# First attention of a two-layer kernel: mask, row maximum and copy to SBUF in one VectorE operation per head, in place of mask matmuls and a VectorE reduction

**Profiler page.** The page is one execution under the profiler, slowest core; times in us unless marked ns, Lnnn a source line. Parts: engine busy times, 40 slices in busy tenths (PEclk is TensorE's granted clock), DMA queues, the critical chain, the costliest instruction groups (busy, mean ns, idle before and its releaser), DMA issues.

```text
span 1641.7 us, 32507 instructions
## 1 busy us (share of the span) xinstructions
PE 1459.5 (89%) x11178; PEld 871.2 (53%) x11178; DVE 1038.8 (63%) x2269; ACT 856.7 (52%) x1995; POOL 562.6 (34%) x737
## 2 busy tenths in 40 slices
PE   5889999999999868688999999998986999999997
PEld 3444444444444336355555555555545777777775
DVE  4766867668676649646556565565525677667665
ACT  4666666566666522145445454444544545555553
POOL 2655656556565514000000000000001555555555
PEclk9999999999999969559768787787877999999999
DMA  7100000000000000000000000000001000000000
GB/s 143 25 1 1 1 0 0 0 0 0 0 0 1 1 20 1 1 2 4 2 3 3 3 3 3 3 3 3 3 2 50 1 8 6 2 5 6 6 7 13
DMA packets 40258, 13.77 MB, mean 8 GB/s; under 512 B 23440, under 2 KB 39836, under 8 KB 40148
## 3 DMA queue, kind: packets, MB, share of 16 engines
q1 hardware_dynamic: 40148, 12.27, 3.3%
HBM read 9.64 MB, written 2.10 MB: 7 GB/s over the span
## 4 chain that ended last, share of the span: by engine, by line
PE 50%; issue 17%; DVE 16%; POOL 9%; ACT 4%; SPq 1%; DMA 1%; POOLq 0%; ACTq 0%; DVEq 0%
POOL act_lo L687 7%; PE proj_ps L1482 6%; PE proj_ps L1285 6%; PE unit_ps L1379 5%; PE unit_ps L1525 4%; PE proj_ps L1327 4%; PE proj_ps L1287 3%; PE proj_ps L1286 3%; PE unit_ps L1521 3%; DVE negmax L1051 2%; ACT probs L749 2%; DVE negmax L1166 2%; DVE delta L966 2%; PE score_ps L1525 2%; DVE qa L1130 1%
## 5 line engine op out<-in xcount | busy, mean ns | idle before, releaser
L629 POOL TENSOR_TENSOR on_diag<-probs,ident 128x256 f32<-128x256 f32 x256 | 186.7, 729 | 208.0 <-ACT probs L749 205.7
L749 ACT ACTIVATE probs<-unit_ps,negmax 128x128 f32<-128x128 f32 (+3 forms) x352 | 183.7, 533 | 77.0 <-DVE negmax L1051 75.9
L1166 DVE TENSOR_REDUCE negmax<-unit_ps 128x2 f32<-128x768 f32 (+3 forms) x160 | 132.3, 847 | 135.2 <-PE unit_ps L1525 135.2
L687 POOL TENSOR_TENSOR act_lo<-act_s,act_hi 128x512 fp32r<-128x512 f32 x128 | 164.1, 1289 | 144.7 <-ACT act_hi L884 144.5
L851 ACT ACTIVATE pt<-unit_ps 128x256 f32<-128x256 f32 (+1 forms) x192 | 114.4, 632 | 132.4 <-PE unit_ps L1525 129.9
L1051 DVE TENSOR_REDUCE negmax<-unit_ps 128x2 f32<-128x256 f32 (+3 forms) x176 | 141.8, 818 | 55.7 <-PE unit_ps L1379 50.5
L1379 PE MATMUL unit_ps<-k_all,q_all 64*128 64x128 f32 (+3 forms) x704 | 147.5, 497 | 0.0
L1238 DVE TENSOR_TENSOR act_f<-silu,unit_ps 128x512 f32<-128x512 f32 x144 | 97.5, 685 | 76.3 <-ACT silu L900 72.1
L1521 PE MATMUL unit_ps<-sub_bf 32*128 32x96 bf16 (+3 forms) x2816 | 114.7, 218 | 34.7 <-DVE qa L1130 26.3
L612 POOL TENSOR_TENSOR prstd<-pvar,power 128x4 f32<-128x4 f32 x32 | 32.3, 1009 | 329.3 <-DVE pvar L934 328.6
L900 ACT ACTIVATE silu<-unit_ps 128x512 f32<-128x512 f32 x144 | 85.2, 597 | 110.9 <-PE unit_ps L1287 104.4
(11 more groups left out here) (231 smaller groups left out, 3325.1 us busy)
## 6 DMA issues: line engine op xcount, KB each, us to landing
x<-in_L_attn_x SPq DMA_DIRECT2D x8, 256.0 KB, 4.6
out<-x SPq DMA_DIRECT2D x8, 256.0 KB, 2.3
qa<-negmax_rows SPq DMA_DIRECT2D x64, 8.0 KB
w_raw<-in_L_attn_P_q SPq DMA_DIRECT2D x1, 512.0 KB, 5.4
w_raw<-in_L_attn_P_k SPq DMA_DIRECT2D x1, 512.0 KB, 7.3
w_raw<-in_L_attn_P_v SPq DMA_DIRECT2D x1, 512.0 KB, 7.6
po_raw<-in_L_attn_P_o SPq DMA_DIRECT2D x1, 512.0 KB, 4.4
e_raw<-in_L_ffn_Wg SPq DMA_DIRECT2D x4, 128.0 KB, 2.3
```

Source lines behind the costliest of these rows:

```text
L629: nc.gpsimd.tensor_tensor(on_diag[:, u % 2], probs[:, u % NU, :, P * t:P * (t + 1)], ident[:].unsqueeze(1).broadcast_to([P, 2, P]), ALU.mu ...
L687: nc.gpsimd.tensor_tensor(act_lo[:, n % NA, i], (act_s if n else act_f)[:, i], act_hi[:, n % NA, i].bitcast(F32), ALU.subtract).then_inc(s ...
L749: nc.scalar.activation(probs[:, u % NU, i, 0:w], score_units[u % NU][:, i, 0:w], ACT.Exp, bias=negmax[:, t, 2 * c + i:2 * c + i + 1], accu ...
L1166: v.tensor_reduce(negmax[:, t, GH * g + 2 * pair:GH * g + 2 * pair + 2], fill_ps(2 * (SLOTS * g + u))[:, :, at:at + P * (t + 1)], AX_X, AL ...
```

**Timings so far.**

- median of 3 runs: 1648.08 us (1646.0 to 1648.67)
- profiled execution: 1643.52 us, span 1641.7 us
- TensorE (matmul): busy 1459.5 us, 89% of the span
- VectorE: 1038.8 us, 63%
- ScalarE: 856.7 us, 52%
- GpSimd: 562.6 us, 34%
- mean granted TensorE clock: 0.885 of full speed

**Task.**

```python
def _L0_attn_ref(x, P_q, P_k, P_v, P_o):
    Q = jnp.einsum('bmd,hdk->bhmk', x, P_q)
    K = jnp.einsum('bmd,hdk->bhmk', x, P_k)
    V = jnp.einsum('bmd,hdv->bhmv', x, P_v)
    logits = jnp.einsum('bhmk,bhnk->bhmn', Q, K) * math.sqrt(64)
    logits = jnp.where(causal[None, None], logits, -jnp.inf)
    key_weights = jax.nn.softmax(logits, axis=-1)
    o = jnp.einsum('bhmm,bhmv->bhmv', key_weights, V)
    return jnp.einsum('bhmv,hdv->bmd', o, P_o)
```

**Patch.** Each head's scores now go through one fused VectorE operation: it reads them from PSUM, adds a mask row from SBUF (zeros, and in the last 128 columns the causal mask), multiplies by -1, writes the result to SBUF, and keeps the minimum as the negated maximum. There are two of them in a unit, where there was one reduction. ScalarE takes the exponential in SBUF, in place, with scale -1, and waits for each head by itself. TensorE writes no masks and takes a score buffer again once VectorE has read it. The ring of SBUF buffers has four places, and VectorE now waits for GpSimd to be done with the place that it writes. GpSimd sets the zeros of the mask row once. VectorE's turns are written out instead of looped.

```diff
--- before.py
+++ after.py
@@ -45,6 +45,8 @@
 EPS = 1e-5
 STAGES = 4
 NU = 3
+NP = 4
+BEYOND = 3.0e38
 
 
 def build(nc, a, out):
@@ -69,7 +71,8 @@
         x = sb("x", [P, B, NT, P])
         ident = sb("ident", [P, P])
         ident_bf = sb("ident_bf", [P, P], BF16)
-        after_f = sb("after_f", [P, P])
+        mask_row = sb("mask_row", [P, T])
+        after_f = mask_row[:, T - P:T]
         after_bf = sb("after_bf", [P, P], BF16)
         sub_bf = sb("sub_bf", [P, 3, 4, P], BF16)
         power = sb("power", [P, NT])
@@ -164,7 +167,7 @@
             vw = sb("vw", [P, PAIRS, T])
             with nc.sbuf_tensor("w0_raw", [P, 3, H * DK], F32) as w0_raw:
                 pass
-            probs = sb("probs", [P, NU, 2, T])
+            probs = sb("probs", [P, NP, 2, T])
             with nc.sbuf_tensor("sub_f", [P, 3, 4, P], F32) as sub_f:
                 pass
             on_diag = sb("on_diag", [P, 2, 2, P])
@@ -224,7 +227,7 @@
             "w_hi": [(7, 0), (0, 0), (4, 0), (2 * NE + 2, 0)],
             "w_lo": [(3, 0), (0, 0), (6, 0), (2 * NE + 1, 0)],
             "dve_const": [(11, 0), (5, 0), (1, 0), (0, 0)],
-            "pool_const": [(2, 0), (1, 0), (2, 0), (0, 0)],
+            "pool_const": [(3, 0), (1, 0), (2, 0), (0, 0)],
 
             "proj": [(0, 2 * PAIRS), (0, 2), (0, NPROJ), (0, 0)],
             "proj_v": [(0, PAIRS), (0, 0), (0, 0), (0, 0)],
@@ -236,7 +239,7 @@
             "proj_hi": [(0, 0), (0, 0), (0, NPROJ), (0, 0)],
             "proj_lo": [(0, 0), (0, 0), (0, NPROJ), (0, 0)],
             "unit": [(0, PAIRS * NT), (0, 0), (0, PAIRS * NT), (0, NE * IC)],
-            "unit_max": [(0, PAIRS * NT), (0, 0), (0, PAIRS * NT), (0, 0)],
+            "unit_max": [(0, PAIRS * NT * 2), (0, 0), (0, PAIRS * NT), (0, 0)],
             "unit_exp": [(0, PAIRS * NT * 2), (0, 0), (0, 0), (0, NE * IC)],
             "unit_diag": [(0, PAIRS * NT), (0, 0), (0, 0), (0, 0)],
             "diag_sum": [(0, PAIRS * NT), (0, 0), (0, 0), (0, 0)],
@@ -523,7 +526,7 @@
             for i, n in enumerate(("P_q", "P_k", "P_v")):
                 sp.dma_start(w0_raw[:, i].rearrange("p (h k) -> p h k", h=H),
                              a["L0_attn_" + n].rearrange("h d k -> d h k")).then_inc(w0_in, 16)
-            sp.dma_start(after_f[:], a["after"]).then_inc(turn_in, 16)
+            sp.dma_start(after_f, a["after"]).then_inc(turn_in, 16)
             for n, name in enumerate(("ident", "after", "before")):
                 for i in range(P // SUB):
                     sp.dma_start(sub_f[SUB * i:SUB * (i + 1), n], a[name].rearrange("(r p) k -> p r k", p=SUB)).then_inc(turn_in, 16)
@@ -626,7 +629,7 @@
                 pool.wait_ge(s["unit_exp"], level("unit_exp", 0, b, 2 * u + 2))
                 if later:
                     pool.wait_ge(s["diag_sum"], level("diag_sum", 0, b, 0) + (u - 1))
-                nc.gpsimd.tensor_tensor(on_diag[:, u % 2], probs[:, u % NU, :, P * t:P * (t + 1)],
+                nc.gpsimd.tensor_tensor(on_diag[:, u % 2], probs[:, u % NP, :, P * t:P * (t + 1)],
                                         ident[:].unsqueeze(1).broadcast_to([P, 2, P]), ALU.mult).then_inc(s["unit_diag"], 1)
                 pool.wait_ge(s["unit_diag"], level("unit_diag", 0, b, u + 1))
                 if c >= 2 or not isinstance(b, int) or b > 0:
@@ -644,6 +647,7 @@
                     if scored(b):
                         diagonal(b, u)
 
+            nc.gpsimd.memset(mask_row[:, 0:T - P], 0.0).then_inc(s["pool_const"], 1)
             rstds(0, 0, "ln", var, rstd)
             turns(pool, attention_turn)
             nc.gpsimd.memset(xt_pad[:, :, 0:1], 0.0).then_inc(s["pool_const"], 1)
@@ -742,13 +746,11 @@
                             attention_step(b + off, step, n)
                         if not scored(b):
                             continue
-                        act.wait_ge(s["unit_max"], level("unit_max", 0, b, u + 1))
-                        if u >= NU or not isinstance(b, int) or b > 0:
-                            act.wait_ge(s["unit_diag"], level("unit_diag", 0, b, 0) + (u - NU + 1))
                         for i in range(2):
+                            act.wait_ge(s["unit_max"], level("unit_max", 0, b, 2 * u + i + 1))
                             nc.scalar.activation(
-                                probs[:, u % NU, i, 0:w], score_units[u % NU][:, i, 0:w], ACT.Exp,
-                                bias=negmax[:, t, 2 * c + i:2 * c + i + 1],
+                                probs[:, u % NP, i, 0:w], probs[:, u % NP, i, 0:w], ACT.Exp,
+                                bias=negmax[:, t, 2 * c + i:2 * c + i + 1], scale=-1.0,
                                 accum_out=total[:, t, 2 * c + i:2 * c + i + 1]).then_inc(s["unit_exp"], 1)
 
             xt_high(0, 0)
@@ -1048,8 +1050,13 @@
                         u = c * NT + t
                         if scored(b):
                             dve.wait_ge(s["unit"], level("unit", 0, b, u + 1))
-                            v.tensor_reduce(negmax[:, t, 2 * c:2 * c + 2], score_units[u % NU][:, :, 0:P * (t + 1)], AX_X, ALU.max,
-                                            negate=True).then_inc(s["unit_max"], 1)
+                            if u >= NP or not isinstance(b, int) or b > 0:
+                                dve.wait_ge(s["unit_diag"], level("unit_diag", 0, b, 0) + (u - NP + 1))
+                            w = P * (t + 1)
+                            for i in range(2):
+                                v.tensor_tensor_reduce(probs[:, u % NP, i, 0:w], score_units[u % NU][:, i, 0:w],
+                                                       mask_row[:, T - w:T], -1.0, BEYOND, ALU.add, ALU.min,
+                                                       negmax[:, t, 2 * c + i:2 * c + i + 1]).then_inc(s["unit_max"], 1)
                         for step, off, n in steps[u]:
                             attention_step(b + off, step, n)
                         if t == 2 and c >= 1 and scored(b):
@@ -1079,14 +1086,15 @@
                 v.tensor_tensor(w0_lo[:, i], w0_raw[:, i], w0_hi[:, i].bitcast(F32), ALU.subtract).then_inc(s["w_lo"], 1)
             dve.wait_ge(turn_in, N_TURN)
             v.tensor_copy(ident_bf[:], ident[:]).then_inc(s["dve_const"], 1)
-            v.tensor_copy(after_bf[:], after_f[:]).then_inc(s["dve_const"], 1)
+            v.tensor_copy(after_bf[:], after_f).then_inc(s["dve_const"], 1)
             v.tensor_copy(sub_bf[:], sub_f[:]).then_inc(s["dve_const"], 1)
             v.memset(negmax[:], 0.0).then_inc(s["dve_const"], 1)
             v.memset(diag[:], 0.0).then_inc(s["dve_const"], 1)
             attention_step(0, "q", 0)
             attention_step(0, "k", 0)
             dve.wait_ge(x_in, N_X)
-            turns(dve, attention_turn)
+            for b in range(B + 2):
+                attention_turn(b)
 
 
             v.tensor_scalar(one_minus_mu[:], mu[:], -1.0, 1.0, ALU.mult, ALU.add).then_inc(s["dve_const"], 1)
@@ -1364,20 +1372,17 @@
 
 
                             if u >= NU:
-                                pe.wait_ge(s["unit_exp"], level("unit_exp", 0, b, 2 * (u - NU + 1)))
+                                pe.wait_ge(s["unit_max"], level("unit_max", 0, b, 2 * (u - NU + 1)))
                             elif u == 1 and isinstance(b, int) and b == 0:
                                 pe.wait_ge(s["w_hi"], 6)
                             elif u == 2 and isinstance(b, int) and b == 0:
                                 pe.wait_ge(s["w_hi"], 7)
                             elif u < 2 and (not isinstance(b, int) or b > 0):
-                                pe.wait_ge(s["unit_exp"], level("unit_exp", 0, b - 1, 2 * (UNITS - 1 + u)))
-                            for i in range(2):
-                                mm(score_units[u % NU][:, i, P * t:w], ident_bf[:], after_bf[:], start=True, stop=False,
-                                   skip_group_check=True)
+                                pe.wait_ge(s["unit_max"], level("unit_max", 0, b - 1, 2 * (UNITS - 1 + u)))
                             for i in range(2):
                                 rows = slice(DK * i, DK * (i + 1))
                                 ins = mm(score_units[u % NU][:, i, 0:w], q_all[rows, c % 2, P * t:w], k_all[rows, c % 2, 0:w],
-                                         start=False, stop=True, skip_group_check=True)
+                                         start=True, stop=True, skip_group_check=True)
                             ins.then_inc(s["unit"], 1)
                         for step, off, n in steps[u]:
                             if step in ("q", "k", "v", "turn_w", "spread", "turn_y", "turn_x"):
```

**Estimate beforehand.** TensorE sets the pace before; VectorE, at about 58 us a turn, becomes the limit. A turn saves 2.8 us, times eight 22 us, less start and drain 16 us: 1632 us, between 1605 and 1685, 0.57 for faster.

**After the run.** Faster: a run takes 2.6% less time than it did.

The changed kernel takes 1606.19 us (median of 4 runs, 1602.76 to 1611.14) where the kernel before takes 1648.38: a ratio of 0.9744, 95% interval 0.9703 to 0.9785. That is 42 us less, where 16 had been forecast.

What follows compares the result with a forecast made beforehand.

Steps and rivals of the forecast that it cites:

- VectorE's part in the sum: First attention, VectorE a turn: reductions of 26.1 us give way to fused operations of 30.4 plus extremum writes of 6.4 us.
- masks and release together: First attention, TensorE: 9.3 us of mask matmuls and 3.6 us of waits a turn go, leaving about 51 us needed.
- TensorE sets the pace, and the masks' 9.3 us a turn come off it: First attention's steady turns: TensorE busy 60.2 of 65.3 us; 64 mask matmuls of 0.146 us go, nearly all on the path.
- A score buffer that is freed early saves up to 3.6 us a turn: First attention: buffers freed after VectorE's read end weight loads' waits on ScalarE, 24.5 us in the stretch, 3.6 a turn.
- VectorE's part, the reductions and then the fused operations in their place, grows from 26.1 to 36.8 us a turn: First attention: fused operations estimated at 0.68, 0.54, 0.41 and 0.27 us, twice each, 30.4 us, plus 6.4 us of extremum writes.
- The read of the accumulator: VectorE in the first attention: writing the extremum out, estimated at 0.1 us each, 6.4 us for the 64 in a turn.
- VectorE becomes the limit at 58 us a turn: First attention after the change: VectorE needs about 58 us a turn, TensorE about 51, so VectorE limits.
- A turn goes from 65.3 to 62.5 us: First attention, one batch: 2.8 us less with some waits left, times eight 22 us.
- the start and the drain: First attention outside its steady turns: expected to gain less, bringing the 22 us of eight turns to 16 us.
- ScalarE's waiting on VectorE grows if VectorE is slow: First attention: fused operations 0.2 us dearer would make VectorE 71 us a turn, about 1690 us; ScalarE's 94 us waiting grows.

**Why the prediction had the sign right and the size wrong.**

The forecast was 16 us faster; measured were 42. The main cause of the measured outcome is one that the forecast's sum did not have: VectorE hands each head to ScalarE as soon as it is done, where it handed over both at once. With that alone taken back, so that ScalarE waits for both heads, the changed kernel takes 0.9962 of the time before, not 0.9744: 36 of the 42 us are gone. In the profiles three steady turns grow by it from 194.6 to 202.8 us, with TensorE busy the same (175.8 and 175.3), so all of it is idle time. With that alone done to the kernel before, by cutting its reduction in two, the time is 0.9908, 15 us less. Removing the masks is the second cause: with them put back the kernel takes 0.9889, so they are worth 24 us. The shares don't add up to 42, as each is worth more when the other is there.

The step that failed is VectorE's part in the sum: it was booked 10.7 us a turn longer, which made it the limit and took back most of what TensorE saved. Measured were 1.9 us a turn, and it was not the limit. The handover by head was put at nothing. TensorE's side erred the other way: masks and release together were booked at 12.9 us a turn, 103 us in eight turns, far more than the whole change gave. That the sum still came out as a moderate gain is in good part luck, two errors that offset each other.

Point by point:

- **TensorE sets the pace, and the masks' 9.3 us a turn come off it.** The masks do lie on the path, but the size was too large. Without them TensorE is busy 34 us less over the first attention (489.3 to 455.2 us), 4.3 us in each of eight turns, and it is idle 20 us more (41.2 to 61.3 us). The 9.3 us were booked busy time of matmuls. From the start of a pair of masks to the start of the scores are 0.22 us, so 7 us a turn. In these two executions the clock granted without them was a little lower (0.97 to 0.95), which would give some of it back; executions of unchanged work differ by 7 us of busy time, so the 34 are rough.
- **A score buffer that is freed early saves up to 3.6 us a turn.** With the masks in place the early release changed nothing (0.9889 with it, 0.9897 without). Without the masks it was worth about 10 us (0.9744, 0.9807), or 1.3 us a turn, with intervals that overlap. The wait for a free buffer moved from ScalarE to VectorE and did not shrink: 28.3 us from 100 to 550 us before (all three buffers), 38.0 us from 100 to 530 us after.
- **VectorE's part, the reductions and then the fused operations in their place, grows from 26.1 to 36.8 us a turn.** This is the step that failed. The durations of the fused operations were right (0.684 us forecast as 0.68 for 512 columns, 0.284 as 0.27 for 128). But durations of VectorE overlap: two fused operations of 512 columns start 0.61 us apart, and two of 128 columns 0.21 us. The read of the accumulator, for which 0.1 us each was added without a row to take it from, takes 0.08 us and starts together with the next operation, so it adds nothing to VectorE's time. The two heads of a unit take 1.22 us from start to next start. VectorE's busy time rose by 1.9 us a turn (49.0 to 50.9), not by 10.7. The Trainium skill, on the page "VectorE: DVE Perf Modes", section "Two Vector instructions with no wait between them", says that an operation which also writes out its accumulator is two instructions; the trace agrees, with one read of 0.08 us for each operation. The same page's section "The perf-mode tier table" has two-operand operations and reductions out of PSUM both at the single rate; the trace agrees in that the two have the same slope, with 1.04 ns a column for the fused operation, (684 - 284) / 384, and the same for a reduction of one head, (681 - 281) / 384.
- **VectorE becomes the limit at 58 us a turn.** Not as it was meant: in the changed kernel it is busy 50.9 of 64.9 us. But its time is on the path all the same. One more fused operation in each unit, 54 us in all, made the kernel 42 us slower, with VectorE idle 18% of the time and TensorE 13%. Of the 35 us that its first attention grew by in the profile, 13 are idle time of TensorE and 23 are the same matmuls at a lower granted clock (0.91 instead of 0.95), so the price of the delay alone isn't known from it. No engine is full there. The four engines wait for each other in a ring with few buffers and a fixed order, and a delay between two of them can cost time whatever their shares of busy time say; the run with ScalarE waiting for both heads shows that most plainly.
- **A turn goes from 65.3 to 62.5 us.** Both numbers were wrong. The stretch that was read as a turn began at 290 us, inside an output projection that had begun at 286.68 us; the turn was 68.7 us, and it became 64.9. The difference of 2.8 us that was forecast had been 3.8, and the start and the drain, forecast to give less, gave more: the first output projection starts at 138.15 us instead of 147.60. Of these 9.5 us some 4 may be chance, as the same projection starts at 143.3 us in the kernel before with VectorE's turns written out, which is no faster by its median.
- **ScalarE's waiting on VectorE grows if VectorE is slow.** It was named as a danger only. It pointed at the main cause: the changed kernel reduced it, from 43.3 us in three turns to 29.3, while VectorE did more work. Start of VectorE to start of the first exponential fell from 1.26 to 0.72 us in a unit of 512 columns. ScalarE's exponentials, its copies of values and queries and then TensorE's next projection stand behind VectorE's handover in a fixed order: with ScalarE waiting for both heads, TensorE's weight loads waited 18.9 us in three turns for the copy of the values, and 10.7 us without.
- **The other parts.** VectorE's turns written out change nothing (1.0018, 0.9983 to 1.0053). The fourth place in the ring and the exponentials from SBUF were not tried alone; the kernel before with its reduction cut by head (0.9908) and the changed kernel with masks and late release put back (0.9897) differ by less than their intervals, and TensorE is idle 39.6 and 41.2 us in them. But the intervals leave room for up to about 0.8%, and in the one profile of each the stretch is 542.4 and 532.7 us, with TensorE busy 11.3 us longer in the first at a lower granted clock (0.95 and 0.97). So an effect of these parts isn't shown and isn't excluded. The exponential itself became no faster in SBUF: 0.715 us for 512 columns there, 0.684 us out of PSUM.

What stays open is how the gain of the masks and that of the handover divide exactly: in the profiled executions the first attention lost 14 us with the masks put back and 23 us with ScalarE waiting for both heads, in the medians 24 and 36 us. With ScalarE waiting for both heads another 10.8 us lie behind the first attention (1073.6 us instead of 1062.8), in work that the change doesn't touch. The order of the two is the same in both, and over three steady turns (4.0 and 8.3 us), though the intervals of the two ratios (0.9815 to 0.9963 and 0.9920 to 1.0004) overlap.

**What to carry to other kernels.**

When one engine reduces a pair of tiles and another works on each of them, cut the reduction at the tile and signal each: here that raised VectorE's busy time over the whole first attention only from 382 to 395 us, and the next engine starts 0.54 us sooner in such a unit, which was worth 15 us in the kernel before and 36 us in the changed one. Cost an operation by the distance from its start to the next start, not by its duration, and take a turn's length from two starts of the same instruction. And before trusting a saving of busy time on the busiest engine, ask what it will wait for next: of 34 us saved on TensorE, 20 came back as idle time.

**What the runs showed of the hardware.**

A fused operation that adds a row from SBUF, scales, writes to SBUF and keeps a minimum runs as fast out of PSUM as a plain reduction to the maximum of the same width: 0.684 and 0.681 us for 512 columns, 0.284 and 0.281 us for 128. Mask, copy and minimum in one pass cost nothing beside the reduction.

Two changes came with a lower clock on TensorE. With one more fused operation in each unit the mean granted clock of the first attention was 0.91 instead of 0.95, and the same 1836 matmuls were busy 477.8 instead of 455.2 us. Over the whole program its ten executions had 0.857 to 0.870, the kernel before on the same chip 0.869 to 0.882. With ScalarE waiting for both heads, and no work added anywhere, the whole program had 0.858 to 0.877 in ten executions (median 0.867), where the kernel before had a median of 0.876 on that chip; in the first attention it was 0.94. TensorE was idle more in both (74.0 and 81.1 us instead of 61.3), so added work on VectorE isn't needed for it; whether the idle time brought the lower clock isn't shown.
